# A warped-alignment block on eight cores: row differences on 128 partitions, own rows mixed on TensorE, and a new order of the first loads and matmuls

## The edit

- `steps_between` has one matmul for each difference in place of two: the subtrahend's rows are copied by ScalarE to partitions 64 to 127 (`rows_up`, new, every wave), and the weights LESS and MORE hold 1 and -1 over 128 rows. `meeting` takes 128 rows too.
- GpSimd no longer mixes the own rows. TensorE does it with PICK, a scaled identity, into the bank where the aligned rows are then added; the sum on VectorE is gone, and ScalarE copies the result out.
- VectorE adds epsilon to the variance in `stats`, not GpSimd.
- At the start AR is loaded once x has come, and the larger weights once the first ones have. Keys and queries of the first half go ahead of the second's, the matmuls of zeros between them are gone, and so are two ahead of the final mix.

```diff
+        WT = sb("WT", [P, RW + 1, 1 + W + CB])
+        MT = sb("MT", [P, RW, NM * CB])
+        WS, MM = WT[0:HB, :, :], MT[0:HB, :, :]
...
+            sp.dma_start(mk[:, :], mask.rearrange("a k -> k a")).then_inc(ld_mk, 16)
+            sp.wait_ge(ld_x[1], 16)
             sp.dma_start(AR[:, :], rest_in).then_inc(ld_rest, 16)
-            sp.dma_start(mk[:, :], mask.rearrange("a k -> k a")).then_inc(ld_mk, 16)
+            sp.wait_ge(ld_first, 16)
...
-            step.link(G.tensor_scalar(NEGF[:, :], ident[0:HB, 0:HB], -1.0, None, ALU.mult))
+            step.link(G.tensor_tensor(LESS[:, :], ident[:, 0:HB], ident[:, HB:P], ALU.subtract))
+            step.link(G.tensor_tensor(MORE[:, :], ident[:, HB:P], ident[:, 0:HB], ALU.subtract))
+            for lane, at in ((AHEAD, pf), (BACK, 32 + pf)):
+                step.link(G.memset(lane[:, :], 0.0))
+                step.link(G.tensor_scalar(lane[:, 0:1], ident[:, at:at + 1], -1.0, None, ALU.mult))
...
 
-                step.link(G.tensor_scalar(std[:, n, t0:t1], mv[:, n, t0:t1, 1], LN_EPS, None, ALU.add))
                 G.tensor_tensor(rstd[:, n, t0:t1], std[:, n, t0:t1], less_half[:, 0:t1 - t0], ALU.pow).then_inc(done, 1)
 
+            for j in range(2):
+                ins = G.tensor_scalar(PICK[:, j, :], ident[:, :], core_c[:, j:j + 1], None, ALU.mult)
+            ins.then_inc(c_pick, 1)
             pool.wait_ge(x1_ok, 1)
             rstd_of(1, 0, half, pow_ok)
...
 
-            pool.wait_ge(f_ok, len(PAIRS))
-            at = [TILE.index(t) for t in range(Q)]
-            for q in range(QO):
-                G.tensor_scalar(XO[:, q, :], X[:, at[q], :], core_c[:, 0:1], None, ALU.mult)
-                ins = G.tensor_scalar(T1[:, q * D:(q + 1) * D], X[:, at[QO + q], :], core_c[:, 1:2], None, ALU.mult)
-            step.link(ins)
-            own = XO[:, :, :].rearrange("p q d -> p (q d)")
...
             rows_out(1)
-            roots(0)
-            squares(1)
...
             queries_out(0)
+            squares(1)
+            roots(1)
...
+            def rows_up(w):
+
+                at, m = w * CB, w % NM * CB
+                if w + 1 < NS:
+                    act.wait_ge(row_ok, w + 1)
+                else:
+                    act.wait_ge(sum_ok, NS)
+                    act.wait_ge(cd_ps, 1)
+                copy(WT[HB:P, 0:RW, at + 1:at + 1 + CB], WS[:, 0:RW, at:at + CB])
+                if w >= NM:
+                    act.wait_ge(along_ok, (w - NM) // 2 + 1)
+                ins = copy(MT[HB:P, 0, m:m + CB], WS[:, 1, at:at + CB])
+                if w + 1 < NS:
+                    act.wait_ge(m1_ok, w + 1)
+                    ins = copy(WT[HB:P, RW, at:at + CB], MM[:, 1, m:m + CB])
+                ins.then_inc(up_ok, 1)
+
...
+                rows_up(w)
                 if w % 2 == 0 and w >= 2:
                     signs(w // 2 - 1)
...
             nc.scalar.activation(warm[:, 0:1], warm[:, 1:2], ACT.Silu)
+            act.wait_ge(on2_ok, QO)
+            copy(XO[:, :, :].rearrange("p q d -> p (q d)"), PS[:, 7, 0:QO * D]).then_inc(xo_ok, 1)
...
                     ins = V.bn_aggr(mv[:, n, t, :], bst[:, n, t, :])
+                if n:
+                    step.link(ins)
+                    ins = V.tensor_scalar(std[:, n, t0:t1], mv[:, n, t0:t1, 1], LN_EPS, None, ALU.add)
                 ins.then_inc(done, 1)
...
             dve.wait_ge(e_ps, 1)
-            dve.wait_ge(xo_ok, 1)
-            xo = XO[:, :, :].rearrange("p q d -> p (q d)")
-            step.link(V.tensor_tensor(xo, PS[:, 7, 0:QO * D], xo, ALU.add))
-            stats(XO[:, :, :], 3, 0, QO, x3_ok)
+            mixed = PS[:, 7, 0:QO * D].rearrange("p (q d) -> p q d", d=D)
+            stats(mixed, 3, 0, QO, x3_ok)
             dve.wait_ge(x3_ok, 1)
             dve.wait_ge(pow3_ok, 1)
             for t in range(QO):
-                normalise(XNO[:, t, :], XO[:, t, :], 3, t).then_inc(on2_ok, 1)
+                normalise(XNO[:, t, :], mixed[:, t, :], 3, t).then_inc(on2_ok, 1)
...
                 ins.then_inc(q3_ps, 1)
 
             pe.wait_ge(ld_bias, 16)
+            mm(PS[0:KL, 4, 0:D], one[:, 0:KL], BK, stop=False, skip_group_check=True)
             biases(0)
-            mm(PS[0:KL, 4, 0:D], one[:, 0:KL], BK, stop=False, skip_group_check=True)
-            biases(1)
             rows_T(0)
             pe.wait_ge(ld_first, 16)
             mm(PS[0:KL, 4, 0:D], CT3[:, 0:KL], WK, start=False, skip_group_check=True).then_inc(k_ps, 1)
-            stir(7, 1)
             project(0)
             pe.wait_ge(qkw_ok, 1)
             mm(PS[0:KL, 5, 0:HD], one[:, 0:KL], qkw[:, :], skip_group_check=True).then_inc(qkw_ps, 1)
-            stir(7, 3)
             rows_T(1)
-            stir(7, 2)
-            project(1)
+            biases(1)
 
...
 
+            keys_T()
+            project(1)
+            queries_T(0)
+            queries_T(1)
             pe.wait_ge(ld_rest, 16)
             values_in(0)
-            stir(7, 3)
-            keys_T()
-            queries_T(0)
...
                 at, nw, m = k * CB, n * CB, k % NM * CB
+                pe.wait_ge(up_ok, k + n)
                 if b >= 3:
                     pe.wait_ge(left_ok, b - 1)
-                for c, plus, minus in ((0, lambda r: WS[:, r, at + 1:at + 1 + nw], lambda r: WS[:, r, at:at + nw]),
-                                       (2 * CB, lambda r: WS[:, r + 1, at:at + nw], lambda r: MM[:, r, m:m + nw])):
-                    o = [PS[r * HB:(r + 1) * HB, DF[b], c:c + nw] for r in range(RW)]
-                    for r in range(RW if k + 1 < NS else 1):
-                        mm(o[r], ident[0:HB, 0:HB], plus(r), stop=False, skip_group_check=True)
-                    for r in range(RW if k + 1 < NS else 1):
-                        ins = mm(o[r], NEGF[:, :], minus(r), start=False, skip_group_check=True)
+                rows = range(RW if k + 1 < NS else 1)
+                for r in rows:
+                    mm(PS[r * HB:(r + 1) * HB, DF[b], 0:nw], LESS[:, :], WT[:, r, at + 1:at + 1 + nw], skip_group_check=True)
+                for r in rows:
+                    one, two = (MORE, MT[:, 0, m:m + nw]) if r == 0 else (LESS, WT[:, RW, at:at + nw])
+                    ins = mm(PS[r * HB:(r + 1) * HB, DF[b], 2 * CB:2 * CB + nw], one[:, :], two, skip_group_check=True)
                 ins.then_inc(along_ok, 1)
...
                 b = w - pf
-                at, lane = w * CB, NEGF[:, pf:pf + 1]
-                mm(PS[0:1, SUMB, (NB - 1 - b) * CB:(NB - b) * CB], lane, WS[:, rf + 1, at + CB:at:-1], start=False, skip_group_check=True)
-                return mm(PS[0:1, SUMB, b * CB:(b + 1) * CB], NEGF[:, 32 + pf:33 + pf], MM[:, 0, w % NM * CB:(w % NM + 1) * CB],
-                          start=False, skip_group_check=True)
+                at, m = w * CB, w % NM * CB
+                n = P if w + 1 < NS else HB
+                mm(PS[0:HB, SUMB, (NB - 1 - b) * CB:(NB - b) * CB], AHEAD[0:n, :], WT[0:n, rf + 1, at + CB:at:-1], start=False, skip_group_check=True)
...
-            stir(7, 2)
+            pe.wait_ge(c_pick, 1)
+            at = [TILE.index(t) for t in range(Q)]
+            for q in range(QO):
+                for j in range(2):
+                    mm(PS[:, 7, q * D:(q + 1) * D], PICK[:, j, :], X[:, at[QO * j + q], :], start=q == 0 and j == 0, stop=False,
+                       skip_group_check=True)
...
             for q in range(QO):
-                ins = mm(PS[:, 7, q * D:(q + 1) * D], PM[:, q * P:(q + 1) * P], CKP[:, :])
+                ins = mm(PS[:, 7, q * D:(q + 1) * D], PM[:, q * P:(q + 1) * P], CKP[:, :], start=False, skip_group_check=True)
```

More of the change, by code:

```diff
@@ L188, in build @@
         DP = PT[0:HB, :, :, :].rearrange("p h c t -> p (h c t)")[:, 3 * SL:3 * SL + RW * W].rearrange("p (r n) -> p r n", r=RW)
-        WS = sb("WS", [HB, RW + 1, 1 + W + CB])
-        MM = sb("MM", [HB, RW, NM * CB])
+        WT = sb("WT", [P, RW + 1, 1 + W + CB])
+        MT = sb("MT", [P, RW, NM * CB])
+        WS, MM = WT[0:HB, :, :], MT[0:HB, :, :]
         US, LS = (sb(n, [P, 2, 2 * CB], F16) for n in ("US", "LS"))
@@ L195, in build @@
         jtmp = WS[0:2, 0, 0:W]
-        NEG, FARI, NEGF = sb("NEG", [P, P], F16), sb("FARI", [P, P], F16), sb("NEGF", [HB, HB])
+        NEG, FARI = sb("NEG", [P, P], F16), sb("FARI", [P, P], F16)
+        LESS, MORE, AHEAD, BACK = (sb(n, [P, HB]) for n in ("LESS", "MORE", "AHEAD", "BACK"))
         SEL = sb("SEL", [P, 4 * NI], F16)
-        T1 = QN
+        PICK = sb("PICK", [P, 2, P])
         FT = sb("FT", [P, NS, RW, NI])
@@ L255, in build @@
         dld = [sem(f"dld{w}") for w in range(len(CUTS) - 1)]
-        c_eps, var_ok, std_ok, kss_ok, kst_ok, qss_ok, qst_ok, pow_ok, pow2_ok, pow3_ok, x3_ok = map(sem, (
-            "c_eps", "var_ok", "std_ok", "kss_ok", "kst_ok", "qss_ok", "qst_ok", "pow_ok", "pow2_ok", "pow3_ok", "x3_ok"))
+        c_pick, c_eps, var_ok, std_ok, kss_ok, kst_ok, qss_ok, qst_ok, pow_ok, pow2_ok, pow3_ok, x3_ok = map(sem, (
```

(57 more changed lines are left out.)

## What the kernel has to compute

```python
x = x + xattn(layernorm(x), ctx, ctx, mask)       # 512 rows of 128, 16 heads of 8, 77 keys, q and k normalised per head
x = x + ffn(layernorm(x))                         # 128 -> 384 -> 128, silu(gate) * up, int weights / 127
x = x + align(ctx, layernorm(x))                  # small: 77 rows, large: 512 rows
x = x + moe(layernorm(x))                         # 8 experts of 256, the best two by a sparse mixer

def align(small, large):
    D = pairwise_euclidean(small, large)          # 77 x 512
    R = dtw_cost(D)                               # R[i,j] = D[i,j] + min(R[i-1,j], R[i,j-1], R[i-1,j-1])
    i_idx, j_idx, valid = backtrack(R)            # from the last cell, smallest of diagonal, up, left
    return zeros(512, 128).at[j_idx].add(small[i_idx] * valid[:, None])
```

## Where the time went without the edit

| | us |
|---|---|
| median of 3 runs | 165.85 (165.68 to 165.87) |
| profiled execution | 165.85 |
| its span, slowest core (others 161.2 to 163.9) | 164.1 |
| PE busy | 132.2 (81%) |
| DVE busy | 102.2 (62%) |
| POOL busy | 40.6 (25%) |

### One profiled run, no edit

The page is one execution under the profiler, slowest core; times in us unless marked ns, Lnnn a source line. Parts: engine busy times, 40 slices in busy tenths (PEclk is TensorE's granted clock), DMA queues, the critical chain, the costliest instruction groups (busy, mean ns, idle before and its releaser), DMA issues.

```text
span 164.1 us, 2839 instructions; the slowest of 8 cores (161.2 to 164.1 us)
## 1 busy us (share of the span) xinstructions
PE 132.2 (81%) x1002; PEld 100.3 (61%) x1007; DVE 102.2 (62%) x417; ACT 46.2 (28%) x103; POOL 40.6 (25%) x100
## 2 busy tenths in 40 slices
PE   6997999998678599399999999993333349899992
PEld 1665779997567277176567677662221224789992
DVE  1566996036653648989898988355444453696552
ACT  3235535556309244111222111153000000331220
POOL 6960998896424200000000000015000002000000
PEclk9999999999999959855555555555555555999999
DMA  7799780000000000160000000000000000000001
GB/s 115 197 329 308 216 173 4 0 4 0 0 0 2 14 15 14 30 150 2 0 0 4 0 0 6 0 0 0 0 0 0 0 0 0 6 0 0 4 0 32
DMA packets 2246, 6.67 MB, mean 41 GB/s; under 512 B 334, under 2 KB 1464, under 8 KB 1976
## 3 DMA queue, kind: packets, MB, share of 16 engines
q1 hardware_dynamic: 2047, 6.18, 13.8%
q10 hardware_dynamic: 185, 0.31, 1.3%
HBM read 5.28 MB, written 1.21 MB: 40 GB/s over the span
## 4 chain that ended last, share of the span: by engine, by line
PE 59%; DVE 23%; issue 5%; DMA 5%; ACT 3%; POOL 2%; POOLq 0%; DVEq 0%; ACTq 0%; SPq 0%
PE PS L1036 55%; DVE hit L932 7%; DVE WS L906 3%; DMA cost_skewed<-PT 3%; DVE MM L901 2%; DMA PT<-cost_skewed 2%; DVE bst L671 2%; PE PS L1150 1%; POOL rstd L447 1%; ACT Q L479 1%; DVE X L790 1%; DVE mv L674 1%; PE PS L1073 1%; DVE XN L678 1%; DVE Q L743 1%
## 5 line engine op out<-in xcount | busy, mean ns | idle before, releaser
L1036 PE MATMUL PS<-WS,ident 64*64 64x128 f32 (+1 forms) x108 | 17.1, 404 | 3.4 <-DVE WS L906 2.8
L1036 PE MATMUL PS<-hs,blk 128*128 128x1 f16 x39 | 7.3, 187 | 14.2 <-DVE hit L932 14.2
L1036 PE MATMUL PS<-idle 128*128 128x512 bf16 (+1 forms) x41 | 16.7, 497 | 1.9 <-POOL idle L340 1.5
L932 DVE SCALAR_TENSOR_TENSOR hit<-JH,PS,FT 128x16 f32<-128x16 f32 x39 | 10.1, 259 | 12.0 <-PE PS L1036 12.0
L906 DVE TENSOR_TENSOR_SCAN WS<-MM,WS,PT 64x64 f32<-64x64 f32 x43 | 14.8, 343 | 1.5
L636 ACT ACTIVATE US<-PS,tiny 128x128 f16<-128x128 f32 (+1 forms) x14 | 5.1, 364 | 37.3 <-PE PS L1036 37.3
L1036 PEld LDWEIGHTS PS<-hs,blk 128*128 128x128 f16 x39 | 4.1, 105 | 17.4 <-DVE hit L932 17.4
L465 POOL TENSOR_SCALAR XO<-X,AR 128x128 f32<-128x128 f32 x2 | 1.2, 605 | 54.6 <-DVE FX L882 54.6
L1036 PEld LDWEIGHTS PS<-WS,ident 64*64 64x64 f32 x108 | 9.6, 201 | 5.4 <-DVE WS L906 4.2
L901 DVE TENSOR_TENSOR MM<-WS 64x64 f32<-64x64 f32 x53 | 11.3, 212 | 1.5
L479 ACT ACTIVATE XNT<-PS 128x256 f32<-128x256 f32 x5 | 1.9, 383 | 35.3 <-PE PS L1428 28.2
(11 more groups left out here) (256 smaller groups left out, 306.5 us busy)
## 6 DMA issues: line engine op xcount, KB each, us to landing
MW<-in_moe_dram SPq DMA_DIRECT2D x1, 2048.0 KB, 13.4
MW<-in_moe_dram SPq DMA_DIRECT2D x1, 1028.0 KB, 16.0
cost_skewed<-W13L SPq DMA_DIRECT2D x2, 448.0 KB, 4.8
wi<-in_ffn_dram SPq DMA_DIRECT2D x1, 576.0 KB, 7.3
PT<-cost_skewed SPq DMA_DIRECT2D x1, 416.0 KB, 5.0
AR<-in_rest_dram SPq DMA_DIRECT2D x1, 258.0 KB, 5.3
X<-in_x_dram SPq DMA_DIRECT2D x2, 128.0 KB, 2.8
AF<-in_first_dram ACTq DMA_DIRECT2D x1, 243.5 KB, 5.0
```

Of the source, the lines that this page charges most:

```text
L932: V.scalar_tensor_tensor(hit[:, :, :], JH[:, :, :], came, bc(FT[:, i // RW:i // RW + NB, i % RW, i // RW].unsqueeze(2), [P, NB, 2]), ALU.i ...
L1036: return nc.tensor.matmul(o, l, r, start=start, stop=stop, **kw)
```

## Measured

New time over old: 0.984, so faster.

| | before | changed |
|---|---|---|
| device time, median | 165.76 us (165.45 to 165.87, 4 runs) | 163.03 us (162.93 to 163.47, 4 runs) |
| ratio to before | | 0.984 (0.9822 to 0.9858) |
| span of the profiled execution, slowest core | 164.1 us | 161.7 us |
| spread of the cores | 161.2 to 164.1 | 160.2 to 161.7 |

What follows compares the result with a forecast made beforehand. VectorE was taken to pace most waves, with TensorE behind in the last eight. Gains of 2.8 + 0.7 + 0.2 + 0.5 less 0.7 made 3.5 us, so 162.3 us, range 160.6 to 164.1.

Steps and rivals of the forecast that it cites:

- TensorE's backlog behind the last waves: From the last scan to the walk: with single difference matmuls the backlog nearly goes and the walk starts 2.8 us sooner.
- First looks of the walk: Start of the walk: looks no longer run beside GpSimd's mixing of own rows, which gives about 0.7 us back.
- Final mix: After the walk: the 0.43 us addition goes, PICK matmuls overhang by 0.4, and with the epsilon on VectorE 0.2 is gained.
- The epsilon on VectorE: Stage after the walk: with epsilon added on VectorE, that stage still gains 0.2 us.
- The front: Up to the first rstd: scores perhaps 0.5 us sooner, GpSimd's added work 0.7 us lost; about even.
- The way to the other side: Attention: without zeros TensorE's clock falls to half; with GpSimd's delay over 4 us lost, 166.5 us; slower given 0.05.

## Afterwards

### Why the prediction was right, and where it was not

The forecast was 162.3 us within 160.6 to 164.1, and a gain; measured were 163.03 us against 165.76. Direction and range hold, the gain is 2.7 us and not 3.5. The rstd below is one over the standard deviation, which GpSimd computes for each normalisation. That the sum lies this near is in part luck: by the stretches of the traces, terms that were too good or left out make up 1.7 us, and terms that were too bad 0.7. Point by point:

- **TensorE's backlog behind the last waves (2.8 us forecast, 2.0 measured).** The main cause of the gain. The difference matmuls, one for each difference where there were two, let TensorE catch up behind the last waves: from the end of the last scan to the first look of the walk it is 5.54 us and not 7.55, on all cores. With the new differences alone in the old kernel that stretch was 5.54 us too, with the own rows alone 7.55. The term was too large since the backlog was taken for nearly gone, with the maximum over the meeting places 0.65 us behind the last scan; it starts 1.46 us behind it (3.73 before). The last meeting sums still start 0.74 us behind that scan (3.11 before), and the two code scans behind the maximum start 1.84 us after it, where it had been 1.59, as they now wait for TensorE. That VectorE and not TensorE paces the waves themselves was right: 3.28 us a pair, before and after.
- **First looks of the walk, with GpSimd's mixing gone (0.7 forecast, 0.71 measured).** The fourth look comes 1.60 us after the first and not 2.31, and it does so in each kernel without the mixing on GpSimd and in none with it; with that mixing moved alone it was 1.60. The first and the third look took 0.40 and 0.76 us beside GpSimd and take 0.24 without. By the Trainium skill (SBUF — State Buffer, "SBUF: two separate sides") a VectorE instruction with two SBUF inputs and a GpSimd instruction that reads SBUF lock each other out; the look reads JH and FT there, and the trace agrees, with 0.76 us for a look of 0.24.
- **Final mix (0.2 forecast, 0.5 measured).** The addition of 0.43 us is gone, and the four PICK matmuls overhang by less than 0.1 us and not 0.4: 1.92 us of them lie beside 1.5 us of VectorE's mask.
- **The epsilon on VectorE (counted as a gain in the last stage and at nothing in the feed-forward part; a net loss of 0.25 measured).** It takes 0.11 us off the way to each of two rstds, but 0.47 is lost between the second residual and the last sum of the feed-forward part, 11.08 us and not 10.61, since the instruction stands ahead of what TensorE waits for: 0.22 in one half and 0.25 in the other. Every kernel that has it shows 11.08, and every kernel without it 10.6 to 10.9. No run had it without the other parts, so the cause is read from the order of the instructions. In the last stage it gained 0.13 at the normalisation and nothing at the end.
- **Wave 4 (not foreseen, 0.4 lost).** ScalarE's copies for the first differences queue behind its weight copies, and VectorE waits 1.37 us for them. The forecast had the waves' length unchanged, which is right for their pace; it left out the place of the first copies in ScalarE's queue. With the differences alone in the old kernel the waves were longer too, and with the own rows alone they were not (42.94 us).
- **The front (0.2 lost by the text, nothing on the median).** The first scores were to come 0.5 us sooner. The keys do come earlier, but VectorE reads the scores at 18.1 us as before, with the second half's squares, roots and queries ahead of them in its queue. The forecast let the earlier start of GpSimd's queue cover half of its new work and counted 0.7 us for the rest; it covered all of it. The queue resumes after the keys at 14.61 us and not at 16.07 (slowest cores), and the constants end 0.15 us before the rstd is wanted.

So what is the new order of the first loads and matmuls worth? By itself nothing, and yet without it the change gains nothing: with the old front and all the rest changed the kernel took 166.27 us. With the old front and GpSimd's four masks and two PICK scalings moved behind the first rstds it took 163.2 us. Only that move differs between the two, so the whole 3.1 us hang on GpSimd's queue (the old kernel took 165.9 us beside either of them).

Late constants started the first rstd 3.5 us after the first residual sum of the attention and not 1.7, on every core, and TensorE idled for 2.0 to 2.1 us. On two of the eight cores, the slowest, its granted clock then fell to 0.50, the level of 1.2 GHz, which cost another 0.9 us, and a second fall ahead of wave 4 cost 0.5. GpSimd's queue caps the front too: where three matmuls of zeros put back brought the first scores 0.4 us forward on two cores of the changed kernel, the rstd waited 0.45 us more for GpSimd.

The way to the other side that the prediction named was a clock at half over the attention, as TensorE idles between 8 and 16 us without its zeros. It is there: in that stretch the changed kernel's query transposes take 0.24 us each where the old kernel had 0.13. But the median core reads the first scores at 18.1 us in both, and the 166.5 us did not come. Whether the scores would come earlier at full pace is not shown, as the zeros put back won only 0.3 us of it. Where a falling clock did cost time it was from 43 us on, behind GpSimd's delay. The Trainium skill (TensorE: Matmul & The Clock Gate, "Part 1: The HAM clock gate") gives TensorE an idle level of 1.2 GHz and a busy one of 2.4 GHz, set by how busy it has been of late. In the kernel with the old order and early constants the slowest core agrees: 1.00 from 40 to 42 us, and 0.50 from 44 to 46, after the long wait.

The sum of the medians: -2.0 - 0.7 - 0.5 + 0.5 - 0.2 + 0.4 = -2.5 us, beside 2.7 measured on the slowest core, which is another one in each execution.

### What to carry to other kernels

Before work is added to a helper engine, find the next result that the main chain takes from its queue and the slack there: here some 2.6 us of constants (1.8 for the masks and 1.2 for PICK, less 0.4 for NEGF) against a slack of 0.4 us decided between ratios of 0.984 and 1.001, and moving them behind that result, or starting the queue earlier, were worth the same. Ask of each added instruction what waits behind it in its own queue, not only how long it takes: 0.17 us on VectorE cost 0.2 each time, and copies of 0.24 to 0.31 us on ScalarE, queued behind 1.67 us of others, held a wave for 1.37. Test the parts of a change alone only with their side work out of the way; else a part that saves 2.0 us (the differences) measures as 1.2% slower.

### What the runs showed of the hardware

One program runs its first stages at different speed on different cores. In the kernel of before, VectorE reads the first scores at 15.69 us on one core and at 17.7 to 18.7 on the other seven, with three matmuls of zeros in 0.82 us on the fast core at 7.5 us and in 1.26 on core 0 at 9.3. The profile's view gives a granted clock of 1.00 in both, but there it can't be relied on: a core's clock records begin, at 1.00, only at 4.6 us on the fast core and at 9.8 to 12.6 us on the others, the view prints 1.00 for the time ahead of them too, and the matmuls take twice as long until about then.

In the changed kernel the records of seven cores begin at 15.2 to 17.4 us, so TensorE came to full speed some 6 us later (medians 10.8 and 16.8), and the query transposes take 0.24 us each up to 14.9 us, double of the 0.13 before. The eighth, core 5, started fast and fell back; its view over four stretches (columns as before, then DMA share and GB/s):

```profile
5.00:8.00 3.00, 2.05 (x14) 1.36 (x12) 2.47 (x13) 1.16 (x5) 2.80 (x7) 1.00 0.67 148
8.00:11.00 3.00, 1.81 (x6) 0.90 (x5) 2.65 (x10) 1.48 (x4) 2.22 (x16) 0.51 1.15 317
11.00:15.00 4.00, 4.00 (x22) 4.00 (x22) 1.89 (x5) 1.80 (x4) 1.87 (x6) 0.52 0.87 274
15.00:17.00 2.00, 2.00 (x17) 1.76 (x15) 1.04 (x3) 0.82 (x2) 2.00 (x5) 1.00 1.04 304
```

It reads its first scores at 17.51 us, the others at 18.1 to 18.5. The time of the slowest core didn't see the loss of the fast core, as before the slowest was one of the seven. The Trainium skill (TensorE: Matmul & The Clock Gate, same part) says that the moment at which TensorE speeds up differs between runs of the same kernel; here it differs in the same way between the cores of one run.

A delay early on can cost more than itself later, through the clock, but it need not. In all eight profiled executions the stretch to the end of the square roots took 5.2 to 6.3 us on each core whose clock fell to 0.50 between 55 and 61 us, and 4.95 to 4.99 on each of the others. With the own rows alone moved to TensorE the rstd came 0.81 us late, and on six cores the clock fell there; with the whole change but the old front it came 1.7 us late, and on no core did it fall there. And 64 more rows are free in a difference: at the lower clock an fp32 matmul of 128 columns took 0.41 us with 64 rows and 0.42 with 128.
